# Input load and first statistics ahead of the setups, rotation tables inside the first recurrence

**Trace summary.** The page is one execution under the profiler, slowest core; times in us unless marked ns, Lnnn a source line. Parts: engine busy times, 40 slices in busy tenths (PEclk is TensorE's granted clock), DMA queues, the critical chain, the costliest instruction groups (busy, mean ns, idle before and its releaser), DMA issues.

```text
span 1712.8 us, 43467 instructions
## 1 busy us (share of the span) xinstructions
PE 1521.4 (89%) x14993; PEld 1034.6 (60%) x14993; DVE 1181.7 (69%) x3157; ACT 1243.4 (73%) x3735; POOL 1184.3 (69%) x1220
## 2 busy tenths in 40 slices
PE   3589998999989999899999999899998999989995
PEld 2257556665666666576656665666656656557563
DVE  3566876767776777767777677776767677765663
ACT  1267767977689677886778777797778867787782
POOL 1586777667777497666885677866877759755671
PEclk9999999999999999999999999999999999999998
DMA  3010101101110010100101001110011001010110
GB/s 117 19 23 18 29 20 33 24 17 23 29 33 17 23 33 20 32 17 20 29 20 38 17 20 26 35 24 23 20 30 35 13 21 33 20 29 14 23 29 13
DMA packets 41761, 45.27 MB, mean 26 GB/s; under 512 B 7586, under 2 KB 26572, under 8 KB 41548
## 3 DMA queue, kind: packets, MB, share of 16 engines
q1 hardware_dynamic: 41548, 42.49, 10.4%
HBM read 8.92 MB, written 4.19 MB: 8 GB/s over the span
## 4 chain that ended last, share of the span: by engine, by line
PE 66%; DVE 13%; ACT 9%; issue 8%; POOL 4%; DMA 0%; SPq 0%; DVEq 0%; PEldq 0%; PEld 0%; ACTq 0%; POOLq 0%
PE pQ L670 11%; PE pO L778 6%; PE pT L765 6%; PE pQ L678 5%; PE pS L758 5%; PE pO L785 5%; PE pM L657 5%; PE pM L644 5%; PE pM L651 4%; ACT probs L920 3%; DVE rs L1057 3%; PE pQ L696 2%; PE pS L748 2%; PE pQ L687 2%; DVE rot L1054 2%
## 5 line engine op out<-in xcount | busy, mean ns | idle before, releaser
L1233 POOL TENSOR_TENSOR rot<-rot,rs 128x512 f32<-128x512 f32 x256 | 324.3, 1270 | 148.2 <-DVE rs L1057 148.2
L1238 POOL TENSOR_TENSOR probs<-probs,rl 128x512 f32<-128x512 f32 x256 | 266.3, 1044 | 174.8 <-DVE rl L1114 174.8
L920 ACT ACTIVATE probs<-pS,nmx 128x128 f32<-128x128 f32 x1024 | 362.1, 377 | 30.9 <-DVE nmx L1109 29.8
L1247 POOL TENSOR_TENSOR rot<-rot,rnorm 128x512 f32<-128x512 f32 x256 | 264.0, 1043 | 78.2 <-ACT rnorm L878 74.4
L670 PE MATMUL pQ<-wqkv_s,hT 128*128 128x512 f32 x512 | 270.5, 625 | 15.7 <-ACT qT L830 8.5
L1054 DVE TENSOR_TENSOR rot<-pQ,tab_c 128x512 f32<-128x512 f32 x256 | 175.6, 686 | 84.1 <-ACT sq L872 83.0
L872 ACT ACTIVATE sq<-pQ 128x512 f32<-128x512 f32 x256 | 153.1, 602 | 98.1 <-PE pQ L670 95.2
L920 ACT ACTIVATION_READ_ACCUMULATOR probs<-pS,nmx 128x1 f32 x1024 | 222.3, 217 | 0.0
L1109 DVE TENSOR_REDUCE nmx<-pS 128x4 f32<-128x512 f32 x256 | 171.9, 683 | 59.4 <-PE pS L758 58.3
L1057 DVE TENSOR_TENSOR rs<-pQ,tab_s 128x256 f32<-128x256 f32 x512 | 190.9, 415 | 0.0
L830 ACT ACTIVATE probsT<-pT 128x512 f32<-128x512 f32 x256 | 154.0, 601 | 40.2 <-PE pT L765 38.7
(11 more groups left out here) (129 smaller groups left out, 3054.4 us busy)
## 6 DMA issues: line engine op xcount, KB each, us to landing
v_even<-v_odd SPq DMA_DIRECT2D x224, 128.0 KB, 2.2
xin<-in_L_attn_x_dram SPq DMA_DIRECT2D x17, 256.0 KB, 3.2
out_dram<-outb SPq DMA_DIRECT2D x16, 256.0 KB, 2.6
wqkv_s<-in_L_ffn_wqkv_dram SPq DMA_DIRECT2D x2, 768.0 KB
cst<-const_dram SPq DMA_DIRECT2D x1, 960.0 KB, 4.6
w_s<-in_L_ffn_w_dram SPq DMA_DIRECT2D x2, 341.0 KB
wo_s<-in_L_ffn_wo_dram SPq DMA_DIRECT2D x2, 256.0 KB
w_s<-in_L_ffn_w_dram SPq DMA_DIRECT2D x4, 64.0 KB
```

The costliest lines, as they stand in the source:

```text
L920: last = activation(probs[:, (n - 1) % 2, h, :], pS[:, (n - 1) % 2, h * P:(h + 1) * P], ACT.Exp, bias=nmx[:, (n - 1) % 2, h:h + 1], accum_ ...
L1233: g.tensor_tensor(rot[:, slot, a, :], rot[:, slot, a, :], rs[:, slot, a, :], ALU.add).then_inc(s_rope_add, 1)
L1238: g.tensor_tensor(pair, pair, rl[:, (n - 1) % 2, :].unsqueeze(2).to_broadcast([P, 4, P]), ALU.mult).then_inc(s_p_norm, 1)
L1247: g.tensor_tensor(x, x, scale, ALU.mult).then_inc(s_qk_scale, 1)
```

**Timings so far.**

| | before |
|---|---|
| median of 3 executions | 1712.63 us (1711.51 to 1712.63) |
| the profiled execution, its own time | 1714.6 us |
| its span in the profile | 1712.8 us |
| busy share PE / DVE / ACT / POOL | 89% / 69% / 73% / 69% |
| chain that ended last, by engine | PE 66%, DVE 13%, ACT 9%, issue 8%, POOL 4% |
| first transfer issued (tables) | 0.72 us |
| transfer of the first input issued | 5.43 us |
| from its issue to its landing | 4.4 us |
| median from issue to landing, 17 loads of an input | 3.2 us |

**Task.**

```python
x = x + _layernorm(ssd_forward(_layernorm(x), W_xproj, dt_bias, A_log, D))
x = x + _layernorm(_ffn(_layernorm(x), wqkv, q_scale, k_scale, wo, ln_g, ln_b, w1, b1, w2, b2))

def ssd_forward(x, ...):
    dt, Bm, Cm = split(x @ W_xproj.T)          # 1, 64 and 64 columns
    dt = softplus(dt + dt_bias); A = -exp(A_log)
    return ssd_minimal_discrete(x * dt, A * dt, Bm, Cm, T) + x * D

def _layer(x, ...):                            # two of them, 8 heads of 64, window 64
    q, k, v = split(shift_token(x) @ wqkv)
    q, k = l2norm(q) * q_scale, l2norm(k) * k_scale
    q, k = rotary_xpos(q, k)                   # cosines, sines and a scale by position
    x = x + local_attention(q, k, v) @ wo
    a, g = split((layernorm(shift_token(x)) * ln_g + ln_b) @ w1 + b1)
    return x + (a * gelu(g)) @ w2 + b2
```

**Change tried.** The load of the first input moves ahead of all the table loads. Two steps, `ready` and `tabs`, are added to the first section. VectorE's order there is: statistics of the input, `ready`, ..., `decay`, `tabs`, `mt`. `ready` does the casts, the sign of `A` and the copies of the projection weights; `tabs` builds the rotation tables. Other positions in the order are raised by two and else unchanged. GpSimd waits for the cleared buffers alone, TensorE for `s_ready`, and `rope` in the first section waits for `s_tabs`.

```diff
-FIRST_THREADS = [ssd_steps(0) + ssd_steps(1) + attention_steps(0, 0) + attention_steps(1, 0) + ssd_steps(0)
+FIRST_THREADS = [[("ready", 0, 0, 0), ("tabs", 0, 0, 0)] + ssd_steps(0) + ssd_steps(1) + attention_steps(0, 0) + attention_steps(1, 0) + ssd_steps(0)
...
 FIRST_ORDER = [
-    0, 1, 2, 3, 4, 7, 6, 8, 5, 9, 11, 10, 12, 13, 14,
+    2, 0, 3, 4, 5, 6, 9, 8, 10, 7, 11, 13, 12, 1, 14, 15, 16,
...
+            load(0, 0)
             sp.dma_start(cst[:, :], const[:, :]).then_inc(s_tables, 16)
...
-            load(0, 0)
             sp.sem_inc(s_stored[1], 16)
...
             pe.wait_ge(s_tables, N_TABLES)
-            pe.wait_ge(s_setup, 2)
+            pe.wait_ge(s_setup, 1)
             turn(pM[:, 0, 0:P], wx_rows[:, :], ident).then_inc(s_wx, 1)
-            pe.wait_ge(s_wx, 2)
+            pe.wait_ge(s_ready, 1)
...
+                    if name == "ready":
+                        dve.wait_ge(s_tables, N_TABLES)
+                        v.tensor_copy(ident_h[:, :], ident)
+                        v.tensor_copy(masks_h[:, :, :], cst[:, 3 * P:7 * P].rearrange("p (k j) -> p k j", k=4))
+                        dve.wait_ge(s_rows, 1)
+                        v.tensor_scalar(ssd_par[:, 3:4], ssd_par[:, 3:4], -1.0, None, ALU.mult)
+                        dve.wait_ge(s_wx, 1)
+                        v.tensor_copy(wx_bc[:, :], pM[:, 0, 0:P])
+                        v.tensor_copy(wx_tok[:, 1:1 + STATE], pM[:, 0, 0:STATE]).then_inc(s_ready, 1)
+                    elif name == "tabs":
+                        hf = DH // 2
+                        v.tensor_scalar(scales[:, :, 0, :], scales[:, :, 0, :], QK_SCALE, None,
+                                        ALU.mult).then_inc(s_scaled, 1)
+                        dve.wait_ge(s_scaled, 1)
+                        for l in range(DEPTH):
+                            wide = [P, BLK, 2, DH]
+                            v.tensor_tensor(tab_c[:, l, :, :, :], rope_cos,
+                                            scales[:, l, :, :].unsqueeze(1).to_broadcast(wide), ALU.mult)
+                            for a, b in ((0, hf), (hf, 0)):
+                                last = v.tensor_tensor(tab_s[:, l, :, :, a:a + hf], rope_sin[:, :, :, a:a + hf],
+                                                       scales[:, l, :, b:b + hf].unsqueeze(1).to_broadcast([P, BLK, 2, hf]),
+                                                       ALU.mult)
+                        last.then_inc(s_tabs, 1)
...
                         dve.wait_ge(s_square, count.nth("square", n))
+                        if count.first:
+                            dve.wait_ge(s_tabs, 1)
...
-            dve.wait_ge(s_tables, N_TABLES)
-            v.tensor_copy(ident_h[:, :], ident)
...
-            dve.wait_ge(s_wx, 2)
             section(Count(0, FIRST, FIRST_ORDER))
...
-            pool.wait_ge(s_setup, 2)
+            pool.wait_ge(s_setup, 1)
             section(Count(0, FIRST, FIRST_ORDER))
```

More of the change, by code:

```diff
@@ L470, in build @@
         s_wx = semaphore("s_wx")
+        s_ready = semaphore("s_ready")
+        s_tabs = semaphore("s_tabs")
         s_scaled = semaphore("s_scaled")
@@ L977, in section @@
                 for name, z, layer, arg, n in count.steps():
-                    if name == "shift_hi":
+                    if name == "ready":
[21 more added lines that the diff above has]
+                        last.then_inc(s_tabs, 1)
+                    elif name == "shift_hi":
                         dve.wait_ge(s_turn_x, count.so_far("turn_x"))
```

**Forecast.** Until the first transposes at 19.58 us, waits on transfers and setups bound the kernel, not throughput. Both branches meeting at about 11 us gain 8.6 us, moved rotation tables cost nothing: 1712.6 - 8.6 = 1704.0 us, likeliest 1702.0 to 1707.0 us.

**Effect.** The edit hardly moved the run time (-0.39%).

| | before | after |
|---|---|---|
| median of 10 executions each | 1712.63 us (1711.51 to 1715.32) | 1705.68 us (1703.64 to 1710.33) |
| ratio, with its 95% interval | | 0.9961 (0.995 to 0.9972) |
| the profiled execution, its own time | 1714.6 us | 1708.63 us |
| its span in the profile | 1712.8 us | 1706.8 us |
| busy share PE / DVE / ACT / POOL | 89% / 69% / 73% / 69% | 89% / 69% / 73% / 69% |

The account below looks back on a forecast made before the run.

Parts of the forecast that it names:

- What is gained ahead of the first transposes moves the whole program.: From TensorE's first transposes at 19.58 us the instruction order is unchanged, so the opening's 8.6 us gain shortens the whole program.
- The input lands between 3.9 and 5.1 us and is ready between 10.1 and 11.3 us.: Opening, input branch: load issued at 0.72 instead of 5.43 us, taking 3.2 to 4.4 us, then 6.15 us to normalise.
- The tables go out one issue later and land at about 9.4 us.: Opening, table branch: the input's load ahead delays the table transfers by about 0.5 us, from a landing at 8.9 us.
- The setups that stay take 1.2 to 1.8 us behind the landing.: Opening, after the tables: remaining setups of 1.7 us, partly overlapped by TensorE's transpose, ready between 10.6 and 11.2 us.
- The rotation tables fit into VectorE's idle 3.82 us and cost nothing.: First recurrence, behind VectorE's decay work: 2.8 us of table building fits the idle time with 1 us to spare.
- The danger named in the forecast: TensorE's clock dips shift: 70 us more at 0.83 cost about 12 us, giving 1716 us; slower by over 0.2%: 0.02.

**Why the prediction was right, and which term was mis-sized.**

The forecast was 1704.0 us, 8.6 us faster; measured were 1705.68 us, inside its range, and 6.7 us (4.8 to 8.6) by the ratio. **The main cause is the earlier start of the whole program**: TensorE's first transposes of the normalised input begin at 11.88 instead of 19.58 us, 7.7 us earlier, and all that follows moves with them.

*What is gained ahead of the first transposes moves the whole program.* Right, and shown by seven kernels whose starts differ:

| kernel | start of these transposes, against before | time, against before (95% interval) |
|---|---|---|
| early load alone | +1.6 us | +1.2 us (-0.7 to +2.9) |
| new order, load put back | -3.4 us | -3.3 us (-5.5 to -1.0) |
| the change, rotation tables ahead of the start | -5.4 us | -5.1 us (-7.0 to -3.3) |
| the change, input on ScalarE's queue | -6.2 us | -8.4 us (-11.5 to -5.1) |
| the change, small table transfers first | -7.3 us | -7.4 us (-9.6 to -5.1) |
| the change itself | -7.7 us | -6.7 us (-8.6 to -4.8) |
| the change, weights held until the tables are there | -9.4 us | -10.3 us (-13.9 to -6.7) |

The starts are from one trace each, the times are the ratios times the median before. Each interval holds its start's shift, so a microsecond of start is a microsecond of time as far as these runs can tell.

*The input lands between 3.9 and 5.1 us and is ready between 10.1 and 11.3 us.* Somewhat too late: it landed by 3.65 us, and GpSimd had it normalised at 9.7 us. This branch did not set the start. Both parts of the change are needed for that. With the early load alone, statistics still behind the setups, the kernel took 1714.9 us, no gain. With the new order alone, the input arriving at 9.9 us, it took 1711.25 us, 3.3 us faster by the ratio against 6.7 us.

*The tables go out one issue later and land at about 9.4 us.* **This is the term that was mis-sized.** They landed at 10.84 us. The forecast added only the issue slot of 0.5 us to the landing of before, 8.9 us. What it left out was measured: with the weights held back until the tables were there, and the input still first, the tables landed at 8.9 us and the last 0.5 KB transfer took 3.3 instead of 5.3 us. So the transfers behind the tables cost 1.9 us of landing. What the 256 KB ahead of them cost is not separated from this, as no run held the weights back with the input still behind the tables.

In the kernel before, the input's load stood between the last table transfer and the weights; moving it away made the weights the direct neighbour. That this place in the queue is the reason is a reading, and stays open. For it speaks that with the load put back there the tables landed at 8.9 us again, and that in the changed kernel's trace 67 packets of 2 to 8 KB pass among the last transfer's 128 small ones, and none with the weights held. Against it speaks that in the kernel with the rotation tables ahead of the start the last transfer, also next to the weights, took only 3.8 us, about as before the change (3.9 us); it landed late, at 10.3 us, because it went out 1.0 us later, at 6.55 us. A late landing as such was not chance: four other kernels with the input early and the weights not held had landings of 10.3 to 11.3 us. The Trainium skill ("DMA: Bandwidth & Descriptors", Issuing engines are not separate DMA queues) says that issuing from several engines saves only the time to issue. The run with the input issued by ScalarE agrees: the tables landed no earlier, at 11.2 us.

*The setups that stay take 1.2 to 1.8 us behind the landing.* They took 11.88 - 10.84 = 1.04 us, since TensorE's transpose of the projection rows ran beside the two casts to bfloat16. The landing came 1.4 us later than forecast and these setups were some 0.6 us shorter than forecast, and the second miss hides part of the first, which is luck. Together they make a start at 11.88 us where 11.0 us was forecast: 0.9 us of the 1.9 us by which the gain fell short.

*The rotation tables fit into VectorE's idle 3.82 us and cost nothing.* Right: 1.01 us of that idle time were left over, and the step behind it came 7.68 us earlier, no less than the rest. With the rotation tables put back ahead of the start, landing to start took 3.8 instead of 1.04 us and the kernel 1709.09 us.

*The rest, 7.7 us of start against 6.7 us of time,* lies within the interval. In the two profiled executions the lead shrank from 7.1 us at the first store to 6.4 us at the next and 5.2 us near 1,628 us, and was 6.0 us at the end. The largest of these steps falls together with a stretch (1500 to 1520 us) where the granted clock was 0.91 after and 1.00 before. No run held the clock fixed, so that the clock is what cost this lead is read from the traces and not shown by experiment. The danger named in the forecast, some 70 us more at a granted clock of 0.83 and a loss of about 12 us, did not come about. The clock does go with the scatter: the five of the changed kernel's ten executions at a mean granted clock of 0.992 or more took 1703.64 to 1705.99 us, the five below it 1705.38 to 1710.33 us.

**What to carry to other kernels.**

Where a program opens with waits and then runs a fixed order of work at a steady rate, each microsecond by which its first real work starts earlier can come off the end in full, as it did here within the intervals; look for the last transfer that the start waits for, and not only at the work behind it. Moving a load forward helps only if what consumes it moves too. Work needed late (here the rotation tables) can be free in a long wait of its engine. It is worth trying to hold transfers needed late (here the weights) until those that the start needs have landed: here that moved the start by another 1.7 us, until the normalised input set it.

**What the runs showed of the hardware.**

A transfer of 0.5 KB, spread over 128 partitions in single elements, took longer from issue to landing (5.3 us) than the transfer of 960 KB issued ahead of it (4.8 us). Its small elements alone do not explain this: the three others of its kind took 3.3 to 3.6 us, and it took 3.3 us itself with the weights held. The Trainium skill ("DMA: Bandwidth & Descriptors", Why a DMA increments its semaphore by 16 and not by 1) says that one descriptor moves one contiguous run of the last dimension. The trace agrees: 128 packets under 512 B pass while this transfer of 128 single elements is the last to land. Bringing the four transfers of this kind to the front did not help, as each issue takes 0.47 us of the queue and the four held back the issue of the large table by 2 us.

The same kernel's executions differ by more than the effect of many changes to its opening: the kernel before ran from 1710.62 to 1718.86 us on one chip, and single profiled executions mislead. The kernel with the rotation tables ahead of the start began its work 2.3 us later than the changed kernel, and yet its profiled execution was shorter, a span of 1703.5 us at a mean granted clock of 0.993 against 1706.8 us at 0.989. The windows of 1500 to 1520 us show one of the differences; of the kernel with the rotation tables ahead of the start:

```profile
1500.00:1520.00 20.00, 15.55 (x171) 8.86 (x160) 15.39 (x39) 17.58 (x57) 9.21 (x10) 1.00 0.21 55
```

Its clock is at the full 1.00 there, against 0.91 in the changed kernel's. The medians of ten executions have them the other way round, 1709.09 and 1705.68 us, as the starts do, though the intervals of the two ratios overlap.
